# Table phases moved into the routing stages, expert stages unrolled with another order and another split of the copies

## The diff under test

- The two table phases are gone. Their VectorE instructions now follow the last routing step within encode and within recurrent; the blocks of zeros are written by SP with plain transfers instead of GpSimd's indirect ones.
- The experts phase has no loop any more. Registers are read once in four tiles on each engine that needs them, by one load. ScalarE copies the transposed rows, and in the first mixture the transposed hidden rows too; in the second mixture VectorE still copies the hidden ones. TensorE transposes the hidden rows of the tile two behind the one whose up product it runs (before: one behind), and the down product is three behind (before: two). Row buffers are eight instead of four, loaded eight tiles ahead.
- In decode the four weight loads for the second mixture are issued one at a time, after the loads of tiles 9, 12, 15 and 18, instead of all after the first joined tile; those for the recurrence come after tile 21 instead of 8. GpSimd drains at three places instead of eight.
- In recurrent GpSimd scatters two tiles at a time and drains after tiles 7, 15, 23 and 27 instead of 7, 15, 23 and 31.

```diff
+def sp_pads(sp, c, t, sorted_rows):
+    sp.wait_ge(t["free_ready"], 1)
+    for e in range(EXPERTS):
+        row = sp.value_load(t["free"][0:1, e:e + 1], min_val=0, max_val=EXPERTS * REGION - P)
+        sp.dma_start(sorted_rows[bass.ds(row, P), :], c["zeros"][:]).then_inc(t["padded"], 16)
+    sp.wait_ge(t["padded"], 16 * EXPERTS)
...
+def dve_table(nc, dve, c, kept, t):
...
+    nc.vector.tensor_copy(t["free"][:], kept["taken"][:]).then_inc(t["free_ready"], 1)
+
+    step(nc.vector.tensor_tensor(need_f[:], kept["taken"][:], c["row_base"][:], ALU.subtract))
...
+            sp_pads(sp, c, table, scr["sorted0"])
...
+            dve.wait_ge(r["rows_ready"], LEAD + TURNS)
+            dve_table(nc, dve, c, keep["route0"], table)
...
-def load_experts(sp, keep, e, d, names):
+def load_experts(sp, keep, e, d, names, parts=(0, 1, 2, 3)):
     up, down, up_b, down_b = names
-    sp.dma_start(e["up"][:], d[up]).then_inc(keep["experts_loaded"], 16)
-    sp.dma_start(e["down"][:], d[down]).then_inc(keep["experts_loaded"], 16)
-    sp.dma_start(e["up_b"][:], d[up_b].partition_broadcast(P)).then_inc(keep["experts_loaded"], 16)
-    sp.dma_start(e["down_b"][:], d[down_b].partition_broadcast(P)).then_inc(keep["experts_loaded"], 16)
+    for part in parts:
+        tile, src = ((e["up"], d[up]), (e["down"], d[down]), (e["up_b"], d[up_b].partition_broadcast(P)),
+                     (e["down_b"], d[down_b].partition_broadcast(P)))[part]
+        sp.dma_start(tile[:], src).then_inc(keep["experts_loaded"], 16)
+AHEAD = 8
+LAG = 2
...
+        def loader(eng, part, table, limit):
+            sets = [[eng.alloc_register(f"{tag}_{part}{k}_{s}") for s in range(SLOTS)] for k in range(2)]
+            def load(turn):
+                eng.load(sets[turn % 2], kept[table][0:1, turn * SLOTS:(turn + 1) * SLOTS])
+                return [eng.snap(r).with_bounds(min_val=0, max_val=limit) for r in sets[turn % 2]]
+            return load
...
+            row_of = loader(sp, "row", "tile_row", EXPERTS * REGION - P)
+            for n in range(-AHEAD, tiles):
+                k = n + AHEAD
+                if k < tiles:
+                    if k % SLOTS == 0:
+                        at_rows = row_of(k // SLOTS)
+                    if k >= AHEAD:
+                        sp.wait_ge(rows_transposed, k - AHEAD + 1)
+                    sp.dma_start(rows[k % AHEAD][:], sorted_rows[bass.ds(at_rows[k % SLOTS], P), :])\
+                        .then_inc(rows_loaded[k % AHEAD], 16)
+                if n >= 0:
+                    sp.wait_ge(y_ready, n + 1)
+                    sp.dma_start(out_rows[n * P:(n + 1) * P, :], y[n % SLOTS][:]).then_inc(y_saved[n % SLOTS], 16)
             for s in range(SLOTS):
-                sp.wait_ge(y_saved[s], LEAD + 16 * (last_turn + 1))
+                sp.wait_ge(y_saved[s], 16 * len(range(s, tiles, SLOTS)))
...
-                experts = experts_of(pe, i, "middle")
+            expert_of, experts = loader(pe, "up", "tile_expert", EXPERTS - 1), {}
+            for tick in TICKS:
+                if 0 <= (n := tick) < tiles:
+                    if n == 0:
+                        experts.update(enumerate(expert_of(0)))
+                    pe.wait_ge(rowsT_ready, n + 1)
+                    if n >= SLOTS:
+                        pe.wait_ge(hT_ready, n - SLOTS + 1)
+                    nc.tensor.matmul(wide[n % SLOTS][:], lhsT=rowsT[n % SLOTS][:], rhs=tile_of(e["up"], experts[n]),
+                                     start=True, stop=True).then_inc(up_done, 1)
+                if 0 <= (n := tick + 2) < tiles:
+                    pe.wait_ge(rows_loaded[n % AHEAD], 16 * (n // AHEAD + 1))
+                    if n >= 2:
+                        pe.wait_ge(rowsT_ready, n - 1)
+                    nc.tensor.transpose(turned_rows[n % 2][:, 0:P], rows[n % AHEAD][:], c["ident"][:]).then_inc(rows_transposed, 1)
+                if 0 <= (n := tick - LAG) < tiles:
+                    pe.wait_ge(h_ready, n + 1)
+                    for k in range(blocks):
+                        last = nc.tensor.transpose(wide[n % SLOTS][:, k * P:(k + 1) * P], h[n % SLOTS][:, k * P:(k + 1) * P],
+                                                   c["ident"][:])
+                    last.then_inc(h_transposed, 1)
+                if 0 <= (n := tick - LAG - 1) < tiles:
+                    pe.wait_ge(hT_ready, n + 1)
+                    if n >= 2:
+                        pe.wait_ge(y_ready, n - 1)
+                    for k in range(blocks):
+                        last = nc.tensor.matmul(
+                            sums[n % 2][:, 0:P], lhsT=hT[n % SLOTS][:, k * P:(k + 1) * P],
+                            rhs=e["down"][:, bass.ds(experts[n], 1), k, :].rearrange("p o n -> p (o n)"),
+                            start=k == 0, stop=k == blocks - 1)
+                    last.then_inc(down_done, 1)
+                if 0 <= tick < tiles - 1 and tick % SLOTS == SLOTS - 1:
+                    experts.update(enumerate(expert_of((tick + 1) // SLOTS), tick + 1))
...
-                experts = experts_of(dve, i, "middle")
-                for k in range(2, SLOTS + 2):
-                    gated_by(i, k - 1)
-                    biased(i, k, experts)
-                    if k == SLOTS - 1:
-                        experts += experts_of(dve, i + 1, "next")
-                    rows_kept(i, k + 2)
-                    hidden_kept(i, k - 1)
-                    output(i, k - 2, experts)
...
+            expert_of, experts = loader(dve, "bias", "tile_expert", EXPERTS - 1), {}
+            dve.wait_ge(keep["experts_loaded"], loaded)
+            for tick in TICKS:
+                if 0 <= (n := tick - 1) < tiles and gated:
+                    dve.wait_ge(act_ready, n + 1)
+                    nc.vector.tensor_tensor(h[n % SLOTS][:], h[n % SLOTS][:], pre[n % SLOTS][:, FF0:2 * FF0], ALU.mult)\
+                        .then_inc(h_ready, 1)
+                if 0 <= (n := tick) < tiles:
+                    if n == 0:
+                        experts.update(enumerate(expert_of(0)))
+                    dve.wait_ge(up_done, n + 1)
+                    if n >= SLOTS:
+                        dve.wait_ge(h_ready, n - SLOTS + 1)
+                    nc.vector.tensor_tensor(pre[n % SLOTS][:], wide[n % SLOTS][:], tile_of(e["up_b"], experts[n]), ALU.add)\
+                        .then_inc(pre_ready, 1)
+                if 0 <= (n := tick - LAG) < tiles and not gated:
+                    dve.wait_ge(h_transposed, n + 1)
+                    if n >= SLOTS:
+                        dve.wait_ge(down_done, n - SLOTS + 1)
+                    nc.vector.tensor_copy(hT[n % SLOTS][:], wide[n % SLOTS][:, 0:hidden]).then_inc(hT_ready, 1)
+                if 0 <= (n := tick - LAG - 1) < tiles:
+                    dve.wait_ge(down_done, n + 1)
+                    if n >= SLOTS:
+                        dve.wait_ge(y_saved[n % SLOTS], 16 * (n // SLOTS))
+                    nc.vector.tensor_tensor(y[n % SLOTS][:], sums[n % 2][:, 0:P], tile_of(e["down_b"], experts[n]), ALU.add)\
+                        .then_inc(y_ready, 1)
+                if 0 <= tick < tiles - 1 and tick % SLOTS == SLOTS - 1:
+                    experts.update(enumerate(expert_of((tick + 1) // SLOTS), tick + 1))
...
-            def turn(i):
-                for s in range(SLOTS):
-                    act.wait_ge(pre_ready, i * SLOTS + (s + 1))
+            for tick in TICKS:
+                if 0 <= (n := tick + 2) < tiles:
+                    act.wait_ge(rows_transposed, n + 1)
+                    if n >= SLOTS:
+                        act.wait_ge(up_done, n - SLOTS + 1)
+                    nc.scalar.activation(rowsT[n % SLOTS][:], turned_rows[n % 2][:, 0:P], ACT.Copy).then_inc(rowsT_ready, 1)
+                if 0 <= (n := tick - LAG) < tiles and gated:
+                    act.wait_ge(h_transposed, n + 1)
+                    if n >= SLOTS:
+                        act.wait_ge(down_done, n - SLOTS + 1)
+                    nc.scalar.activation(hT[n % SLOTS][:], wide[n % SLOTS][:, 0:hidden], ACT.Copy).then_inc(hT_ready, 1)
+                if 0 <= (n := tick) < tiles:
+                    act.wait_ge(pre_ready, n + 1)
+                    if n >= SLOTS:
+                        act.wait_ge(h_transposed, n - SLOTS + 1)
                     if gated:
-                        nc.scalar.activation(h[s][:, 0:FF0], pre[s][:, 0:FF0], ACT.Silu).then_inc(act_ready, 1)
+                        nc.scalar.activation(h[n % SLOTS][:], pre[n % SLOTS][:, 0:FF0], ACT.Silu).then_inc(act_ready, 1)
                     else:
-                        nc.scalar.activation(h[s][:], pre[s][:], ACT.Gelu_apprx_tanh).then_inc(h_ready, 1)
-
-            turn(0)
-            with act.Fori(0, last_turn) as i:
-                turn(i + 1)
...
-            sp.wait_ge(joined4, 1)
-            load_experts(sp, keep, experts1, d, ("s_w1", "s_w2", "s_b1", "s_b2"))
             for b in range(4, BATCH):
                 load(b)
```

(142 more changed lines are left out.)

79 lines of the change are left out of this document (5 added, 74 removed).

## What the kernel has to compute

```python
gout = xt @ Wg.T; topv, topi = jax.lax.top_k(gout, 2); w = softmax(topv)      # first mixture
h = silu(xt @ W1[e].T + b1[e]) * (xt @ W2[e].T + b2[e])                       # 256 wide each
eo = h @ W3[e].T + b3[e]                                                      # sum over picks, weighted by w
...
routes = argmax(softmax(t @ switch_w + switch_b))                             # second mixture, one pick
y = gelu(t @ w1[e] + b1[e]) @ w2[e] + b2[e]                                   # 512 wide
```

## The kernel as it stood

| | us |
|---|---|
| median of 3 runs | 1523.59 |
| lowest, highest | 1519.33, 1526.02 |
| the profiled execution's own time | 1522.29 |
| its span | 1520.5 |
| PE busy | 1219.3 (80%) |
| DVE busy | 1117.9 (74%) |
| ACT busy | 792.9 (52%) |
| POOL busy | 551.4 (36%) |

### Its profile

The page is one execution under the profiler, slowest core; times in us unless marked ns, Lnnn a source line. Parts: engine busy times, 40 slices in busy tenths (PEclk is TensorE's granted clock), DMA queues, the critical chain, the costliest instruction groups (busy, mean ns, idle before and its releaser), DMA issues. The chain is left out here.

```text
span 1520.5 us, 32562 instructions
## 1 busy us (share of the span) xinstructions
PE 1219.3 (80%) x9948; PEld 800.8 (53%) x9949; DVE 1117.9 (74%) x3371; ACT 792.9 (52%) x2147; POOL 551.4 (36%) x814
## 2 busy tenths in 40 slices
PE   4799999999999998734898579989998799639910
PEld 2456666666666665422555345555554577527710
DVE  3578788888888887636888579999997466437744
ACT  2677878787878786411222146666666354312200
POOL 1223335353535353342000165555541145520055
PEclk9999999999999999856999789999999699669965
DMA  7000000010000000001222450000000001112133
GB/s 272 17 14 14 16 16 31 16 32 15 30 16 29 8 22 8 17 33 45 64 64 64 151 174 22 24 24 22 22 9 2 6 28 38 36 41 58 52 85 90
DMA packets 82999, 65.59 MB, mean 43 GB/s; under 512 B 11440, under 2 KB 77744, under 8 KB 81968
## 3 DMA queue, kind: packets, MB, share of 16 engines
q1 hardware_dynamic: 71552, 46.13, 9.7%
q0 software_dynamic: 6656, 13.64, 2.8%
q10 hardware_dynamic: 4656, 4.10, 0.8%
HBM read 40.76 MB, written 23.07 MB: 42 GB/s over the span
## 5 line engine op out<-in xcount | busy, mean ns | idle before, releaser
L609 PE MATMUL e_bank_turned<-c_matrices,e_probs 128*128 128x128 f32 x1024 | 165.0, 285 | 17.2 <-ACT e_probs_t L841 9.8
L841 ACT ACTIVATE e_probs_t<-e_bank_turned 128x512 f32<-128x512 f32 x256 | 155.1, 606 | 16.6 <-PE e_bank_turned L609 15.1
L545 POOL TENSOR_TENSOR e_rstd<-e_var_eps,c_minus_half 128x1 f32<-128x1 f32 x128 | 71.3, 578 | 250.2 <-DVE e_var_eps L877 249.8
L963 DVE TENSOR_REDUCE e_neg_max<-e_bank_scores 128x4 f32<-128x512 f32 x160 | 109.6, 685 | 48.9 <-PE e_bank_scores L652 48.5
L609 PEld LDWEIGHTS e_bank_turned<-c_matrices,e_probs 128*128 128x128 f32 x1024 | 115.9, 145 | 40.9 <-issue 17.0
L1247 PE MATMUL m_wide<-up,m_rowsT 128*128 x224 | 120.0, 618 | 8.9 <-issue 8.3
L619 PE MATMUL e_bank_mix<-e_probs_t,e_values 128*32 128x128 f32 x2048 | 111.4, 290 | 15.9 <-ACT e_probs_t L841 15.6
L800 ACT ACTIVATE e_probs<-e_scores,e_neg_max 128x128 f32<-128x128 f32 x384 | 123.3, 410 | 1.1 <-DVE e_neg_max L999 1.1
L1697 ACT ACTIVATE d_probs_t<-d_bank_turned 128x512 f32<-128x512 f32 x128 | 77.4, 604 | 64.2 <-PE d_bank_turned L1582 63.6
L795 ACT ACTIVATE e_probs<-e_scores 128x512 f32<-128x512 f32 x128 | 82.1, 642 | 42.0 <-DVE e_scores L996 41.4
L548 POOL TENSOR_TENSOR e_k_by_place<-e_q_k_k,c_matrices 128x512 f32<-128x512 f32 x64 | 66.7, 1042 | 102.6 <-DVE e_q_k_k L1007 102.6
(11 more groups left out here) (313 smaller groups left out, 3197.4 us busy)
## 6 DMA issues: line engine op xcount, KB each, us to landing
m_rows<-scratch_sorted SPq DMA_DIRECT2D x112, 64.0 KB
scratch_expert_out<-m_y SPq DMA_DIRECT2D x112, 64.0 KB
e_x_in<-in_x SPq DMA_DIRECT2D x32, 64.0 KB, 1.8
e_ctx_in<-in_ctx SPq DMA_DIRECT2D x32, 64.0 KB, 2.0
up<-in_m_wgv SPq DMA_DIRECT2D x1, 2048.0 KB
up_b<-in_m_bgv SPq DMA_DIRECT2D x1, 2048.0 KB
scratch_ctxT<-e_xT_ctxT SPq DMA_DIRECT2D x32, 64.0 KB
scratch_x<-e_x SPq DMA_DIRECT2D x32, 64.0 KB, 1.7
```

Source lines behind the costliest of these rows:

```text
L609: last = nc.tensor.transpose(turned_bank[:, j * P:(j + 1) * P], pr[k % 3][:, j, :], c["ident"][:])
L841: nc.scalar.activation(pt[k % 2][:], turned_bank[:], ACT.Copy).then_inc(probs_t_ready, 1)
L963: nc.vector.tensor_reduce(nmax[k % 4][:], bank, AX.X, ALU.max, negate=True).then_inc(max_ready, 1)
```

## Timing with the edit

Run time went down by 4.6%.

The kernel after takes 1453.11 us (median of 4 runs, 1448.42 to 1453.48) against 1521.85 us for the kernel before in the same comparison: ratio 0.954, 95% interval 0.951 to 0.957, so 4.6% faster. The prediction was 1476 us, between 1461 and 1492: the way was right, the time lies 23 us off and outside the range.

The account below looks back on a forecast made before the run. Phases follow one another across barriers, so savings in each come off the end; PE was to bound the first mixture's tiles. Tables 14 + 13, experts 12 and decode 8 sum to 47: 1523.6 becomes about 1476 us, between 1461 and 1492.

Parts of the forecast that it names:

- PE's 1.85 busy then bounds: First mixture's experts phase: with two copies off DVE, PE's busy 1.85 us bounds, giving 1.87 to 1.93 us a tile.
- the term of 12 us for the experts: First mixture's experts phase: 72 tiles at 1.87 to 1.93 us give back 10 to 14 us, taken as 12.
- Without two copies DVE drops to about 1.4 us a tile: First mixture's experts phase: VectorE, at 51.02 of 60 us busy, falls to about 1.4 us a tile without two copies.
- The distance and the unrolled code as the way to the slower side: Experts phases: longer bias-activation-gate loop and late code fetch cost 112 tiles 0.5 us each, ending near 1545 us; slower: 0.02.
- the tables' 27: Both routings: the gain forecast from taking the two table phases off the path, set against the rival's 56 us.
- The first table: First routing: table hidden behind GpSimd's last scatters and one barrier gone; first row load from 700.13 to about 685.5, 14 us less.
- The second table and the recurrence: Second routing: SP's eight zero blocks end last, 7 to 9 us after the last counts; load near 1339.5, 13 us less.
- Decode: Decode: weight loads share queues with gathers, delaying the third tile's join 6.42 us; spreading them out gives 8 us less.
- The second experts phase: Second mixture: PE is busy 40.00 of 40 us at 2.30 us per tile, so nothing is gained there.

## Review

### Why the prediction was wrong

The kernel became 68.7 us faster, 1521.9 to 1453.1 us, where 47 us were forecast. The main cause is in the first mixture's experts phase: it went from 157.3 to 127.9 us, and TensorE's turning the hidden rows two tiles behind the up product instead of one is what carries it (below, "the distance"). With that distance alone put back to one, the kernel took 1473.7 us and the phase 148.1 us; with both copies alone put back on VectorE it took 1459.8 and 134.1 us; with only the unrolling left (distance, copies and row buffers put back), 1475.8 and 152.6 us.

- **The step that failed: "PE's 1.85 busy then bounds", and with it the term of 12 us for the experts.** The prediction divided PE's busy time of 53.74 us by 29 tiles and took the 1.85 us for what a tile needs of TensorE. That TensorE would bind was right; what a tile needs of it is 1.63 us: in the kernel after, a window of 60 us holds 36.9 tiles with PE busy in all of it. The rows of the timeline after show why the sum of busy time is more than the need (PE alone, one tile):

```profile
720.05 1.02 PE L1249 MATMUL m_wide<-up,m_rowsT 128*128 x2
...
720.91 0.27 PE L1255 MATMUL m_turned_rows<-c_matrices,m_rows 128*128 128x128 f32 x1
...
721.02 0.38 PE L1259 MATMUL m_wide<-c_matrices,m_h 128*128 128x128 f32 x2
...
721.24 0.61 PE L1267 MATMUL m_sums<-down,m_hT 128*128 x4
...
721.69 1.02 PE L1249 MATMUL m_wide<-up,m_rowsT 128*128 x2
```

  The up product is listed for 1.02 us, but the next matmul starts 0.86 us after it; then come 0.11, 0.22 and 0.45 us to the next starts, 1.64 in all. Each listed duration reaches beyond the next start. Where the engine waits between groups, the last of each group counts its whole duration, and the busy time per tile grows with the number of waits. The trace of the kernel before had the same steps, and what TensorE waited for (PEld is its weight load):

```profile
742.27 0.27 PE L1243 MATMUL m_turned_rows<-c_matrices,m_rows 128*128 128x128 f32 x1
...
742.38 0.38 PE L1253 MATMUL m_wide<-c_matrices,m_h 128*128 128x128 f32 x2
...
742.59 0.67 PE L1261 MATMUL m_sums<-down,m_hT 128*128 x4
...
743.10 1.02 PE L1247 MATMUL m_wide<-up,m_rowsT 128*128 x2
...
743.96 0.27 PE L1243 MATMUL m_turned_rows<-c_matrices,m_rows 128*128 128x128 f32 x1
...
744.27 0.69 DVE L1304 TENSOR_TENSOR m_pre<-m_wide,up_b 128x512 f32<-128x512 f32 x1
...
745.00 0.42 ACT L1362 ACTIVATE m_h<-m_pre 128x256 f32<-128x256 f32 x1 [1.28 <-DVE m_pre L1304]
...
745.13 1.02 PE L1247 MATMUL m_wide<-up,m_rowsT 128*128 x2
...
745.64 0.41 DVE L1310 TENSOR_TENSOR m_h<-m_h,m_pre 128x256 f32<-128x256 f32 x1
...
746.11 0.20 PEld L1253 LDWEIGHTS m_wide<-c_matrices,m_h 128*128 128x128 f32 x2 [0.41 <-DVE m_h L1310]
...
746.85 1.02 PE L1247 MATMUL m_wide<-up,m_rowsT 128*128 x2
...
749.54 1.12 PE L1247 MATMUL m_wide<-up,m_rowsT 128*128 x2 [0.54 <-issue]
```

  From 742.27 to 743.96 TensorE goes once through its steps (0.11, 0.21, 0.51 and 0.86 us) in 1.69 us. The up products then follow at 2.03, 1.72 and 2.69 us, and in the rows between, the transposes wait for the gate. 72 tiles times 0.44 us (2.07 less 1.63) are 32 us; the phase gave 29.4, with its start and end. Section "Identifying the Most-Contended Engine" of the page "Perfetto Trace Analysis" of the Trainium skill says that matmul busy share is no good measure of how close TensorE is to its limit, and names the share of its peak arithmetic and the busy share of the weight loads instead. For the weight loads the traces agree: from before to after PE's share went from 0.90 to 1.00, the weight loads' from 32.19 to 40.63 of 60 us, by 1.26, and the tiles in the window by 1.27.
- **"Without two copies DVE drops to about 1.4 us a tile": true, but the wrong cause was given the gain.** VectorE did drop, from 1.76 to 1.36 us a tile (50.33 us for 37 tiles), yet its 51 of 60 us were not what held the tile back. It was the chain of one tile: up product, bias, activation, gate, transpose. In the kernel before it is 3.01 us long (743.10 to 746.11), and 0.74 us later comes the up product two tiles on (746.85): 3.75 us for two tiles, 1.87 us each. The rest of the 2.07 us is at the register reads and the loop's turn, as before the up product at 749.54. With both copies on ScalarE and the distance still one, the same sum was 3.58 us, 1.79 us a tile; with two tiles of distance it has three tiles, 1.19 us each, and TensorE's 1.63 bounds. With the distance of one and the gate's 0.42 us taken out of that chain, but not off any engine, the phase fell from 148.1 to 134.1 us. The copies, with the row buffers, were worth 4.5 us with the distance of one; the copies alone 6.2 with two; the unrolling 4.7. Unrolling, copies and buffers together gave 9.2 us, near the 12 forecast; the distance, which had no term of its own, gave the other 20.1.
- **The distance and the unrolled code as the way to the slower side** were the strongest rival; it has the distance the wrong way round. It called it two tiles more, where the diff has one more, and that one is what made the phase short. Nor does the window of the kernel after leave room for code that comes late: TensorE is busy in all of its 60 us. Its sum also names too little: 56 us against the tables' 27 would end near 1553 us, and 1545 needs decode's 8 too.
- **The first table: right.** 14 us were forecast, 13.6 measured (11.6 to 15.1 over the executions with this code); the last scatter to the first row load takes 4.8 us against 4.5 forecast.
- **The second table and the recurrence: the mechanism right, the size about right, and part of it hidden.** From the last count to the first row load it took 26.7 us (1326.13 to 1352.85) and takes 12.4 (1272.76 to 1285.12), 14.4 less; eight blocks of zeros took 8.04 us on SP, within the forecast 7 to 9. Over the whole phase the profiled execution gave 10.8 us, where 13 were forecast. In it TensorE was at 1.2 GHz for the phase's first 37 us, in the kernel before for about 22 of the first 30. In the execution with the same code whose clock went nearly as before, with the weight loads in decode put back (mean granted clock of its first three slices of 10 us 0.63, 0.54 and 0.78; before 0.61, 0.56 and 0.75), the phase took 155.5 us, 15.7 less than before. Other executions of this code lie between 155.5 and 160.5 us.
- **Decode: the mechanism right, a second one missed.** The weight loads' place was forecast at 8 us and is 9.5, measured by putting back the loads of the second mixture and of the recurrence alone; the third tile's join then waited 5.88 us for its gather, 2.15 without it. GpSimd's five fewer drains were in the diff and had no term in the sum; put back alone they cost 4.2 us.
- **The second experts phase: right.** Nothing was forecast, as TensorE had been full at 2.30 us a tile. The phase gave 0.9 us, about the 0.7 us by which three executions with this code differ (100.0 to 100.7).

The terms' errors, 17.4 in the experts, 6.0 in decode, 1.1 in the last two phases, less 0.4 and 2.2 in the table terms, are the 22 us between 47 and 68.8.

### What to carry to other kernels

Take an engine's need per tile from the starts of its instructions in a stretch where it doesn't wait, not from busy time divided by tiles; for a pipelined engine the second holds part of the waiting. Before a copy is moved to another engine, follow one tile from engine to engine up to the start, on the first engine, of the tile that has to wait for it, and divide that time by how many tiles further on that one is: here one more tile of distance was worth 18.5 to 20.1 us, and the two copies 4.5 to 6.2 (the row buffers count in with the 18.5 and with the 4.5). And give every line of a diff a term in the sum, the drains too.

### What the runs showed that was not expected

TensorE's clock at the start of the recurrent phase differs between executions of the same code. In the kernel after (columns as above; the phase begins at 1124.78):

```profile
1124.80:1134.80 10.00, 6.24 (x12) 3.35 (x12) 4.98 (x17) 3.67 (x7) 1.18 (x2) 0.50 0.00 0
1134.80:1144.80 10.00, 8.90 (x32) 7.47 (x32) 3.62 (x15) 2.61 (x11) 0.22 (x1) 0.50 0.00 1
1144.80:1154.80 10.00, 10.00 (x41) 8.88 (x40) 3.97 (x17) 3.48 (x14) 2.02 (x7) 0.50 0.05 15
1154.80:1164.80 10.00, 10.00 (x49) 8.76 (x47) 4.09 (x18) 3.82 (x17) 2.44 (x7) 0.63 0.04 13
1164.80:1174.80 10.00, 9.69 (x63) 7.14 (x61) 6.61 (x29) 4.97 (x22) 2.99 (x9) 1.00 0.05 14
```

And in the run with the drains put back in decode, where the recurrent phase is unchanged and begins at 1127.62:

```profile
1126.00:1136.00 10.00, 4.65 (x10) 2.52 (x10) 4.98 (x17) 3.60 (x7) 1.18 (x2) 0.50 0.00 0
1136.00:1146.00 10.00, 8.69 (x32) 6.51 (x31) 2.88 (x11) 2.70 (x12) 0.00 (x0) 0.61 0.00 1
1146.00:1156.00 10.00, 9.46 (x56) 6.76 (x54) 5.73 (x25) 4.75 (x20) 3.23 (x9) 1.00 0.05 15
1156.00:1166.00 10.00, 9.77 (x57) 7.07 (x56) 5.50 (x24) 4.80 (x21) 2.40 (x8) 1.00 0.07 20
```

In the first slice TensorE was busy for 6.24 of 10 us in the one and 4.65 in the other (which begins 1.6 us ahead of the phase), in the second slice for 8.90 and 8.69. The granted clock is 0.50 (1.2 of 2.4 GHz) until about 1162 us in the first, 37 us into the phase, and until about 1144 in the second, 16 us into it (the slice in which it rises has a mean of 0.63 and 0.61). The phase took 160.3 us in the first and 155.7 in the second; over the seven executions here with that phase's code it lay between 155.5 and 160.5 us, and it goes with the time at 1.2 GHz: about 16 and 21 us of it with 155.7 and 155.5, 27 with 157.9, 32 with 159.3, 37 to 38 in three with 160.3 to 160.5. These 5 us are as large as the drains' term. What decides when the clock comes back was not tried.

A register read costs what the slack of the engines leaves of it. In the kernel after, the up products of the window follow at 1.63 and 1.64 us in every tile, also where the registers are read. With the distance put back to one, the tile at the read takes 2.2 to 2.3 us and the others 1.7 to 1.9. With the distance of two and both copies back on VectorE, which then has next to no slack, it takes about 1.85 us. These are readings of the rows; no run took the reads out.
